# Square roots and inverse roots of a fused network on GpSimd as powers, in place of ScalarE's square root and VectorE's reciprocal

### What is the reference?

```python
k = k * jax.lax.rsqrt(jnp.sum(k * k, -1, keepdims=True) + EPS)
...
on = o * jax.lax.rsqrt(jnp.mean(o * o, -1, keepdims=True) + EPS) * onorm_w
o = g * jax.nn.silu(on)
return o.reshape(Bb, Tt, H * DH) @ Wo
...
gate_hidden = jnp.einsum('nh,erh->ner', x, W_A)
scores = jnp.sqrt(jnp.sum(gate_hidden * gate_hidden, axis=-1))
topk_scores, topk_idx = jax.lax.top_k(scores, K)
topk_w = jax.nn.softmax(topk_scores, axis=-1)
...
out = jnp.einsum('neh,ne->nh', y, w_full)
```

### What does the change do?

The three kinds of root are computed by GpSimd as `x ** 0.5` or `x ** -0.5`, with the exponent in a constant tile. For the attention output the power -0.5 gives the inverse root at once, so VectorE's reciprocal falls away. The router scores are copied out of PSUM by ScalarE first. The loads of the square root table, and the load of the Silu table behind them, are no longer written.

```diff
-        O_STEPS = 3
+        O_STEPS = 2
...
             pool.memset(diagonal(starts.rearrange("p a b -> p (a b)")), 1.0).then_inc(cleared, 1)
+            pool.wait_ge(loads.const, 16)
+            pool.wait_ge(k_step, 3)
+            pool.tensor_tensor(K_INV, K_INV2, cst["half"], ALU.pow).then_inc(k_rooted, 1)
+            for s in range(SUBS):
+                pool.wait_ge(o_step, 2 * (s + 1))
+                pool.tensor_tensor(inv_rms[:, s], sums[:, s], cst["minus_half"], ALU.pow).then_inc(o_rooted, 1)
...
-            act.preload_act_table(ACT.Sqrt)
-            act.wait_ge(k_step, 3)
-            act.activation(K_INV, K_INV2, ACT.Sqrt).then_inc(k_rooted, 1)
...
                 act.activation(o_sq[s], ps[:, 2 * s:2 * s + 2, :].rearrange("p a b -> p (a b)"),
                                ACT.Square).then_inc(o_squared, 1)
-                act.wait_ge(o_step, O_STEPS * s + 2)
-                act.activation(root[:, s], sums[:, s], ACT.Sqrt).then_inc(o_rooted, 1)
-            act.preload_act_table(ACT.Silu)
...
             moe.norm.invert_root(act, 0)
-            act.preload_act_table(ACT.Sqrt)
             moe.act_hidden(act, 0)
...
                 dve.wait_ge(o_rooted, s + 1)
-                dve.reciprocal(inv_rms[:, s], root[:, s]).then_inc(o_step, 1)
-                dve.wait_ge(o_step, O_STEPS * (s + 1))
...
     def act_score(self, act, i):
         act.wait_ge(self.score_summed, i + 1)
-        act.activation(self.score, self.ps[:, self.SMALL, 0:EXPERTS], ACT.Sqrt).then_inc(self.score_rooted, 1)
+        act.activation(self.score, self.ps[:, self.SMALL, 0:EXPERTS], ACT.Copy).then_inc(self.score_kept, 1)
...
+    def pool_root(self, pool, i):
+        pool.wait_ge(self.score_kept, i + 1)
+        pool.tensor_tensor(self.score, self.score, self.mem.cst["half"][:, 0:EXPERTS],
+                           ALU.pow).then_inc(self.score_rooted, 1)
...
         def _(pool):
+            moe.pool_root(pool, 0)
             ssm.pool_start(pool)
...
+                if s == 2:
+                    moe.pool_root(pool, 1)
...
+        "half": np.full((P, L), 0.5, f),
+        "minus_half": np.full((P, HEADS), -0.5, f),
```

More of the change, by code:

```diff
@@ L252, in phase_attention @@
     nega = part([P, 2])
-    eps_q, sums, root, inv_rms = (part([P, SUBS, HEADS]) for _ in range(4))
+    eps_q, sums, inv_rms = (part([P, SUBS, HEADS]) for _ in range(3))
     gate_at = mem.used
@@ L884, in __init__ @@
         self.gap, self.one_plus, self.share1, self.share2 = (part([P, 1]) for _ in range(4))
-        (self.hid_summed, self.hid_squared, self.score_summed, self.score_rooted, self.route, self.gap_exp,
+        (self.hid_summed, self.hid_squared, self.score_summed, self.score_kept, self.score_rooted, self.route, self.gap_exp,
          self.share_ready, self.share_spread, self.share_kept, self.gate_summed,
@@ L888, in __init__ @@
          self.residual) = named(nc, mem.ctx, " ".join("moe_" + s for s in (
-             "hid_summed hid_squared score_summed score_rooted route gap_exp share_ready share_spread share_kept "
+             "hid_summed hid_squared score_summed score_kept score_rooted route gap_exp share_ready share_spread share_kept "
              "gate_summed up_summed tanh_ready gate_read gate_shared act_ready down_step residual").split()))
```

### Where does the old version spend its time?

One profiled execution on the slowest core, in us unless ns is written; L12 is line 12 of the kernel. 1 busy time (PEld: TensorE's weight loads), 2 busy tenths in 40 slices (PEclk: granted clock), 3 DMA queues, 4 the chain that ended last, 5 costly groups with the idle time before them and its releaser, 6 DMA issues.

```text
span 311.6 us, 6041 instructions; the slowest of 8 cores (304.2 to 311.6 us)
## 1 busy us (share of the span) xinstructions
PE 254.4 (82%) x2450; PEld 209.1 (67%) x2450; DVE 204.1 (65%) x410; ACT 153.6 (49%) x363; POOL 60.4 (19%) x62
## 2 busy tenths in 40 slices
PE   5989758845944968999999999994958989978783
PEld 3868547734824857798999999984948635744252
DVE  0026999999899706414518024669994897999941
ACT  1015766663485023544554135459750475949603
POOL 0010000000000000005404131134642224355510
PEclk9799978795995899999999999998695699999795
DMA  7999998000000000006900000061000005200000
GB/s 144 333 308 338 333 324 304 3 2 0 2 1 2 2 4 4 2 0 170 369 5 3 0 2 0 2 215 56 2 0 0 3 1 166 107 2 0 17 0 17
DMA packets 6891, 25.27 MB, mean 81 GB/s; under 512 B 896, under 2 KB 1856, under 8 KB 5968
## 3 DMA queue, kind: packets, MB, share of 16 engines
q1 hardware_dynamic: 6864, 24.90, 24.7%
HBM read 24.60 MB, written 0.29 MB: 80 GB/s over the span
## 4 chain that ended last, share of the span: by engine, by line
PE 25%; DVE 10%; issue 8%; ACT 6%; POOL 5%; ACTq 0%; POOLq 0%; DVEq 0%
PE ps_layers L982 6%; PE ps_layers L970 5%; POOL scratch L1435 5%; DVE scratch L1329 3%; ACT scratch L1309 2%; PE ps_layers L1200 2%; DVE scratch L1395 2%; PE ps_layers L956 2%; PE ps_layers L940 1%; PE ps_layers L1214 1%; DVE scratch L1368 1%; PE ps_layers L118 1%; ACT L1014 1%; PE ps_layers L135 1%; DVE scratch L1063 1%
## 5 line engine op out<-in xcount | busy, mean ns | idle before, releaser
L1309 ACT ACTIVATE scratch<-scratch 128x124 f32<-128x124 f32 x128 | 38.4, 392 | 7.3 <-DVE scratch L1395 4.8
L1200 PE MATMUL ps_layers<-scratch,const 128*128 128x512 f32 x64 | 34.0, 657 | 2.2 <-POOL scratch L1435 2.2
L648 DVE SCALAR_TENSOR_TENSOR scratch<-scratch,vec 128x256 f32<-128x256 f32 x72 | 29.9, 502 | 0.3 <-ACT scratch L534 0.3
L1089 POOL TENSOR_TENSOR scratch<-scratch 128x512 f32<-128x512 f32 x16 | 20.6, 1308 | 47.5 <-DVE scratch L1063 44.0
L1395 DVE TENSOR_TENSOR_SCAN scratch<-scratch,ps_layers 128x512 f32<-128x512 f32 x23 | 27.7, 1211 | 0.0
L381 PE MATMUL ps_layers<-scratch 128*128 128x256 f32 x96 | 26.1, 432 | 0.8 <-ACT scratch L534 0.8
L982 PE MATMUL ps_layers<-scratch 128*128 128x128 f32 x128 | 19.4, 315 | 8.3 <-DVE scratch L1072 8.3
L1435 POOL TENSOR_TENSOR scratch<-scratch,w_up_early 128x512 f32<-128x512 f32 x16 | 18.9, 1185 | 32.2 <-DVE scratch L1395 21.1
L456 PE MATMUL ps_layers<-scratch 32*32 32x64 f32 x768 | 14.7, 242 | 12.6 <-ACT scratch L614 8.1
L982 PEld LDWEIGHTS ps_layers<-scratch 128*128 128x128 f32 x128 | 18.2, 226 | 8.9 <-DVE scratch L1072 8.9
L381 PEld LDWEIGHTS ps_layers<-scratch 128*128 128x128 f32 x96 | 20.6, 220 | 4.6 <-ACT scratch L534 1.2
(11 more groups left out here) (200 smaller groups left out, 518.5 us busy)
## 6 DMA issues: line engine op xcount, KB each, us to landing
scratch<-in_Wkqv SPq DMA_DIRECT2D x1, 3072.0 KB, 18.8
scratch<-in_x_and_W SPq DMA_DIRECT2D x4, 512.0 KB, 8.5
w_up_early<-in_W_up SPq DMA_DIRECT2D x4, 512.0 KB, 19.7
w_down_early<-in_W_down SPq DMA_DIRECT2D x4, 512.0 KB, 21.0
scratch<-in_W_up SPq DMA_DIRECT2D x4, 512.0 KB, 9.2
scratch<-in_W_down SPq DMA_DIRECT2D x4, 512.0 KB, 10.5
scratch<-in_Wg SPq DMA_DIRECT2D x1, 1024.0 KB, 20.6
scratch<-in_Wo SPq DMA_DIRECT2D x1, 1024.0 KB, 23.9
```

What stands on the lines that cost most here:

```text
L648: dve.scalar_tensor_tensor(own, padded[n % 2][:, kind * SEQ:(kind + 1) * SEQ, j:j + L], tap_weight(kind, n, j), own, ALU.mult, ALU.add).th ...
L1089: pool.tensor_tensor(self.gated[s % GATED], self.gated[s % GATED], self.shares_sb[i][:, e:e + 1].broadcast_to([P, FC, P]), ALU.mult).then_ ...
L1200: pe.matmul(self.ps[:, self.SUMS, :], self.mem.cst["ident"], self.weighed[(i * STATES + n) % Y_BUFFERS].rearrange("p a b -> p (a b)"), sta ...
L1309: a = act.activation(out[:, c, :, 1:L], self.delta[i].rearrange("p c (q l) -> p c q l", l=L)[:, c, :, 1:L], ACT.Exp, scale=self.neg_a[:, w ...
```

### How fast was the old version?

| what | value |
|---|---|
| measured time, median of three runs | 313.2 us (lowest 312.32) |
| profiled execution, slowest core (3) | span 311.6 us |
| spans of the eight cores | 304.2 to 311.6 us |
| busy TensorE / VectorE / ScalarE / GpSimd | 254.4 / 204.1 / 153.6 / 60.4 us |
| share of the chain that ended last | PE 25%, DVE 10%, ACT 6%, POOL 5% |
| root of the key lengths, L594 | starts at 84.99 us, 0.23 us |
| first reader of that root on VectorE, L761 | starts at 88.90 us |
| load of the square root table ahead of L594 | starts at 82.24 us, 1.28 us |
| router score root, L997, first half | starts at 141.42 us, 0.18 us |

### Did it help?

Slower: a run takes 5.3% more time than it did.

| kernel | median, us | kernel before beside it | ratio | 95% interval |
|---|---|---|---|---|
| changed kernel | 330.1 | 313.2 | 1.0533 | 1.0427 to 1.064 |
| all three kinds of power made products | 316.4 | 314.2 | 1.0071 | 1.0005 to 1.0136 |
| only the powers of the attention output left | 320.1 | 311.5 | 1.024 | 1.0152 to 1.0328 |
| kernel before with the key root alone as a power | 319.3 | 314.2 | 1.0171 | 1.0081 to 1.026 |
| changed, table of Exp and Tanh loaded early | 324.7 | 314.2 | 1.0337 | 1.0239 to 1.0435 |

The change makes the kernel 5.3% slower, about 16.7 us on 313.2.

A forecast was written before the change was run, and what follows sets the result against it. The prediction took the program as bound by one chain after another; -0.9 (Silu), +0.2 (normalisation), +0.4 (score's power) and +1.1 (Tanh) gave +0.8 us on 313.2, so 314.0 us, between 311.5 and 319.0.

The forecast's parts named there:

- the size of the power: GpSimd power, no row showing one: ten to twenty times a product's 2.6 ns a column, 0.5 to 0.9 us for 16.
- The place of the power in the chain: Three places matter: key lengths before the triangular solves, normalisation of the attention output, router ahead of the experts.
- The key root's slack: Before the triangular solves: about 3.9 us until the root's first reader, which a power of 32 columns should not use up.
- The output's inverse root: Attention output, second half of tokens: one 128x16 power replaces root and reciprocal, 0.54 us to the multiply; net +0.2 us.
- The Silu table: Attention output: its 1.28 us load goes, first Silu starts up to 2 us earlier; 0.9 us of gain counted.
- the load before the Tanh: Router: a 1.28 us table load moves from under the choice of experts to just before the Tanh; 1.1 us lost.
- The scores' power: Router: a 128x8 power added on the chain after the copy from PSUM, 0.3 to 0.5 us; +0.4 us in the sum.
- The prediction's own way to a slower kernel: Power done element by element, 3 us for 16 columns: halves, score and key root delayed, about 322 us; slower by over 2%: 0.12.
- the prediction's other terms: Terms of the sum besides the powers: -0.9 us for the Silu and +1.1 us for the Tanh.

### Why was the prediction wrong?

The prediction was 314.0 us, between 311.5 and 319.0, on 313.2 before; the changed kernel took 330.1 us, ratio 1.053.

**The main cause: a power on GpSimd costs some 160 ns a column, and it stands on the critical chain four times (key lengths, the two halves of the attention output, router scores).** It took 1.64 us for 128x8, 2.90 us for 128x16 and 6.02 us or more for 128x32. From 8 to 16 columns the step is 1.26 us, 158 ns a column, with about 0.4 us beside. By that line 32 columns would be 5.4 us (an estimate from these two); the rest of the 6.02 us and more goes with VectorE's work beside it. GpSimd's product of 128x512 took 1.27 us, 2.5 ns a column. With the three kinds of power turned into products of the same tiles, on the same engine with the same hand-overs, the ratio to the kernel before was 1.0071 instead of 1.0533: the powers, with what they set off, are 4.6 of the 5.3 per cent, about 14 us. The median core's span fell from 323.0 to 310.1 us.

**The step that failed was the size of the power.** No row showed one, and the prediction took it as ten to twenty times a product's column: 0.5 to 0.9 us for 16 columns and 0.3 to 0.5 us for 8, with the hand-over. It is over sixty times a product's 2.5 ns. The place of the power in the chain was read rightly; its size was three to six times too small. The Trainium skill's page GPSIMD Engine Reference, section 3.1 Elementwise, has GpSimd about twice as slow as VectorE in an elementwise sum. The traces agree for the product (1.27 us against 0.68 us of VectorE for 128x512). The power is far outside that relation: 128x16 took 2.90 us, and GpSimd's own product of that size 0.22 us.

**The key root's slack was counted as enough, and it was not.** The prediction held that 32 columns should not use up the 3.9 us between the root's start and its first reader; the power needs 6.0 us at least. VectorE then waits 2.1 us or more in front of a serial solve that gives nothing back (17.4 us in every run). On some cores, others in each run, the power took 8.0 or 9.1 us. With the key root alone moved the kernel took 319.3 us, ratio 1.0171.

**The output's inverse root: +0.2 us was forecast, about +4.6 us came.** The power of 2.90 us stands in for 0.57 us of root, reciprocal and hand-overs, and the second half's sum waits for the first half's multiply, so it counts twice. The prediction counted the second half alone. With these powers left and the others made products the kernel was 1.7 per cent slower than with none.

**The Silu table: forecast a gain of 0.9 us, real but smaller.** With products in place of the powers the way from the first Square of the output to the first half's residual was 13.3 us against 13.9 before, 0.6 us less, of which 0.5 us lie behind the second half's multiply. The table load is gone as forecast.

**The router: the load before the Tanh was forecast rightly, the power was not.** 1.1 us was forecast for the load; Tanh started 1.4 us later behind the Exp. With the table of both loaded early it followed at once. The Trainium skill's page ScalarE: Activation LUTs, section Table sets: the hidden batching unit, puts Ln with Exp in one set and Exp with Tanh in another; the trace agrees, with no load ahead of the Exp and one of 1.28 us ahead of the Tanh. The scores' power was 1.64 us, not 0.3 to 0.5.

**The clock was left out.** On core 4 TensorE waited 2.3 us ahead of the second half's transposes and 2.0 and 1.3 us in the router, and then ran the transposes and the first gate products of the experts near the lower of its two levels, 1.2 instead of 2.4 GHz (8 transposes 1.97 us instead of 1.04, 16 gate products 2.08 instead of 1.16; the granted clock from 149 to 163 us was 0.76, and 1.00 in the like stretch before). With 1.9 us of idle products put into each of the two long waits the products were back at full speed on all eight cores, and the two stretches behind the waits 3.2 us shorter by their medians.

**The prediction's own way to a slower kernel had the right size for the power and too small a total.** It put the power at 3 us for 16 columns, which is what was measured (2.90), and gave 322 us, about 9 us more than before. The median core lost 12.8 us; what that way lacked is mainly the clock, some 3 us. The rest up to the 330.1 us of the slowest core stays open: on some cores the key power took 2 or 3 us longer, and what that is worth was not separated. It should have had far more than a chance of 0.12: a range drawn for an operation without any row was too narrow. Without the powers the prediction's other terms summed to about +0.2 us; with products in their place the kernel measured +0.7 per cent, 2.2 us, with an interval from 0.2 to 4.3 us.

### What carries over to other kernels?

An operation of which no trace at hand shows a duration isn't priced by a multiple of another one on the same engine: here 8 to 32 columns of power cost as much as a tile of 128x512 products or several. Small steps on a serial chain (a root of 16 columns at 0.22 us and a reciprocal at 0.25) leave little to win. Leaving out one table load can put another in a worse place: here one of 1.28 us came to stand between the Exp and the Tanh. When a wait on TensorE's path grows by two microseconds, count the clock behind it too: here it was 3.2 us for two such waits.

### What did the runs show of the hardware that was not expected?

- The power on GpSimd: 158 ns a column between 8 and 16 columns, the same to 0.02 us on all cores and in all runs (1.64, 2.90 us), where VectorE was idle or waiting, and for constants as for the output's sums (2.91 and 2.90 us).
- A GpSimd product of 128x32 beside a busy VectorE took 0.84, 2.9 or 3.9 us, and of 128x16 beside an idle one 0.22 us. On each of 16 cores it ended 0.11 to 0.15 us after the end of a VectorE product. The power of 128x32 took 6.0, 8.0 or 9.1 us and ended 5.3 to 5.4 us after the end of one of the same three VectorE products on each of 40 cores. An earlier power did not take the extra away.
- The reverse shows too. In the changed kernel a VectorE operation on 64 columns lasted as long as GpSimd's product of 128x512 beside it; before it took 0.19 us, with no GpSimd product beside it. So it was on all eight cores of either. Core 4 before, then changed:

```profile
144.51 0.19 DVE L1317 TENSOR_SCALAR scratch<-scratch 128x64 f32<-128x64 f32 x1
...
155.04 2.50 POOL L1090 TENSOR_TENSOR scratch<-scratch 128x512 f32<-128x512 f32 x2 [2.52 <-ACT scratch L1002]
155.15 1.22 DVE L1318 TENSOR_SCALAR scratch<-scratch 128x64 f32<-128x64 f32 x1
```

- The same waits lower TensorE's clock on some cores and not on others. How many cores ran the experts' first 16 gate products slowly (1.73 to 2.08 us, against 1.16), by the two waits ahead of them in the router:

| waits of TensorE, us | filled with idle products | slow cores |
|---|---|---|
| 2.0, then 1.3 | no | 12 of 14 |
| 2.0 alone (table loaded early) | no | 1 of 8 |
| 0.6, then 1.3 (score's power a product) | no | 2 of 16 |
| 2.0, then 1.3 | 1.9 us of the first | 0 of 8 |
